# Two recurrent layers with mixture-of-experts on one core: where eps is added to the variance, and where the late steps normalise the next pair

**Trace summary.** The page is one execution under the profiler, slowest core; times in us unless marked ns, Lnnn a source line. Parts: engine busy times, 40 slices in busy tenths (PEclk is TensorE's granted clock), DMA queues, the critical chain, the costliest instruction groups (busy, mean ns, idle before and its releaser), DMA issues. The chain is left out here.

```text
span 1246.1 us, 25921 instructions
## 1 busy us (share of the span) xinstructions
PE 1124.0 (90%) x8336; PEld 930.8 (75%) x8336; DVE 926.4 (74%) x3340; ACT 822.9 (66%) x1982; POOL 643.1 (52%) x1085
## 2 busy tenths in 40 slices
PE   6999999998999999999999948988989888599993
PEld 4888887777777777777777735767767776499993
DVE  6888877777767777777777646888888887378773
ACT  4787786465565666666666626878778787377771
POOL 6777772311231545454545433566565653357875
PEclk9999999999999999999999978999999999799997
DMA  5543432411220222222222223353443432456761
GB/s 173 199 131 123 163 122 103 145 62 62 104 92 27 45 42 44 47 41 49 41 51 39 34 55 88 120 160 113 154 127 134 153 121 86 148 171 215 241 216 55
DMA packets 131734, 133.82 MB, mean 107 GB/s; under 512 B 17654, under 2 KB 110685, under 8 KB 131600
## 3 DMA queue, kind: packets, MB, share of 16 engines
q1 hardware_dynamic: 116176, 103.25, 26.4%
q0 software_dynamic: 14848, 26.77, 8.0%
q10 hardware_dynamic: 576, 2.15, 0.5%
HBM read 67.89 MB, written 62.13 MB: 104 GB/s over the span
## 5 line engine op out<-in xcount | busy, mean ns | idle before, releaser
L436 POOL DMA_INDIRECT ffn<-big,sidx x64 | 92.3, 1442 | 92.8 <-DMA ffn<-big,sidx 85.4
L613 PE MATMUL ps<-W,big 128*128 128x128 f32 x1024 | 139.8, 280 | 0.0
L1181 DVE TENSOR_REDUCE nmx<-ps 128x2 f32<-128x512 f32 x128 | 82.2, 685 | 72.8 <-PE ps L626 72.5
L613 PEld LDWEIGHTS ps<-W,big 128*128 128x128 f32 x1024 | 124.9, 191 | 12.5 <-issue 10.3
L603 PE MATMUL ps<-big,W 128*128 128x256 f32 x512 | 129.7, 392 | 0.7 <-ACT big L899 0.7
L906 ACT ACTIVATE pr<-ps,nmx 128x256 f32<-128x256 f32 x256 | 117.8, 473 | 7.1 <-DVE nmx L1181 6.9
L2336 POOL DMA_INDIRECT out<-X,io x96 | 103.4, 1077 | 28.3 <-issue 28.3
L899 ACT ACTIVATE big<-ps,COL 128x256 f32<-128x256 f32 x64 | 36.2, 565 | 116.0 <-PE ps L595 116.0
L1189 DVE COPY pT<-ps 128x512 f32<-128x512 f32 x128 | 85.5, 688 | 29.6 <-PE ps L635 28.4
L603 PEld LDWEIGHTS ps<-big,W 128*128 128x128 f32 x512 | 90.5, 194 | 15.3 <-ACT big L899 7.0
L894 ACT ACTIVATE big<-ps,BHS 128x256 f32<-128x256 f32 x256 | 101.3, 497 | 0.5 <-PE ps L603 0.5
(11 more groups left out here) (307 smaller groups left out, 3268.1 us busy)
## 6 DMA issues: line engine op xcount, KB each, us to landing
srt<-big SPq DMA_DIRECT2D x16, 1584.0 KB, 6.3
X<-srt SPq DMA_DIRECT2D x24, 800.0 KB
big<-we SPq DMA_DIRECT2D x16, 768.0 KB, 7.6
big<-we SPq DMA_DIRECT2D x16, 384.0 KB, 3.6
X<-srt SPq DMA_DIRECT2D x24, 256.0 KB
big<-x SPq DMA_DIRECT2D x32, 128.0 KB, 2.7
xw<-X SPq DMA_DIRECT2D x32, 128.0 KB, 2.0
ffn<-big SPq DMA_DIRECT2D x32, 128.0 KB, 2.5
```

Of the source, the lines that this page charges most:

```text
L436: pool.indirect_dma_start(out=ffn0[:, :], out_offset=bass.IndirectOffsetOnAxis(ap=sidx[:, at:at + 1], axis=0), in_=ye[i % 2][half, n // 2, ...
L613: last = pe.matmul(pb[4 + g][:, t * C:(t + 1) * C], hT[:, g, f, t * P:(t + 1) * P], W0[:, p // HALF, 1024 + f * C:1024 + (f + 1) * C], sta ...
L1181: last = dve.tensor_reduce(nmx[:, g, h * TPU:(h + 1) * TPU], pb[2 * g + h].rearrange("p (t k) -> p t k", t=TPU), X_AXIS, ALU.max, negate=True)
```

**Timings so far.**

| what | before |
| --- | --- |
| time, median of 3 runs | 1248.3 us (1247.9 to 1254.5) |
| the profiled execution's span | 1246.1 us |
| TensorE busy | 1124.0 us, 90% |
| VectorE busy | 926.4 us, 74% |
| ScalarE busy | 822.9 us, 66% |
| GpSimd busy | 643.1 us, 52% |
| one late step, from a step's first scatter to the next step's (640.48 to 661.60) | 21.12 us |

**Task.**

```python
x = L0_attn_x                                  # (32, 256, 128)
xn = _layernorm(x, axis=-1)                    # (x - m) / sqrt(v + eps), eps = 1e-5
s = _L0_attn_ref(xn, ...)                      # two transformer layers:
    for i in range(2):
        xl = _ln(x, ln1_g[i], ln1_b[i]); q, k, v = xl @ wq + bq, xl @ wk + bk, xl @ wv + bv   # 2 heads of 64, rotary
        probs = softmax(q k^T / 8); x = x + (probs v) @ wo[i]
        xl2 = _ln(x, ln2_g[i], ln2_b[i]); hid = xl2 @ w1[i] + b1[i]
        x = x + (hid * sigmoid(1.702 * hid)) @ w2[i]
g = _silu(_L0_ffn_ref(xn, ...))                # 64 experts, 8 for each token, and a shared one
x = x + s * g
xn = _layernorm(x, axis=-1)
s = _L1_attn_ref(xn, ...)                      # linear attention, 16 heads
g = _silu(_L1_ffn_ref(xn, ...))                # 32 experts, 1 for each token, and a shared one
return x + s * g
```

**Patch.** The buffers of `bn_stats` are twelve numbers wide instead of six. The upper six are set once to a second, constant group with a count of 0, a mean of 0 and a sum of squares of 128 times eps, so that `bn_aggr` over all twelve gives the variance with eps already in it. GpSimd's addition of eps and the drain after it go, in the late first norms and in all second norms; the power alone is left. (Step 0 to 15's own first norms keep six numbers and their addition, as they use the variance twice.)

In late steps the first norm of the next pair moves into the middle of the step: the statistics between the rotary products (`heads_of`) and the row maxima (`largest`), the power between the step's first two scatters on GpSimd (experts 2 and 3 of the group before), and the scaling, in two halves, between the copies of the transposed probabilities (`turned`).

```diff
-        st1 = early([P, 2, 2 * TPU, 6])
+        st1 = early([P, 2, 2 * TPU, 12])
-        st2 = early([P, 2, TPU, 6])
+        st2 = early([P, 2, TPU, 12])
...
                     def front_late(f):
                         pool.wait_ge(s["stats1"], f + 1)
-                        pool.tensor_tensor(ve1[:, 0, 0, :], mv1[:, 0, :, 1], EPS4[:, :], ALU.add)
-                        pool.drain()
-                        pool.tensor_tensor(rs1[:, 0, 0, :], ve1[:, 0, 0, :], MHALF4[:, 0:2 * TPU], ALU.pow)\
+                        pool.tensor_tensor(rs1[:, 0, 0, :], mv1[:, 0, :, 1], MHALF4[:, 0:2 * TPU], ALU.pow)\
                             .then_inc(s["rstd1"], 1)
 
                     def norm2(n, g):
                         pool.wait_ge(s["stats2"], 2 * n + g + 1)
-                        pool.tensor_tensor(ve2[:, g, :], mv2[:, g, :, 1], EPS4[:, 0:TPU], ALU.add)
                         pool.tensor_scalar(nm2[:, g, :], mv2[:, g, :, 0], -1.0, None, ALU.mult)
-                        pool.drain()
-                        pool.tensor_tensor(rs2[:, g, :], ve2[:, g, :], MHALF4[:, 0:TPU], ALU.pow)
+                        pool.tensor_tensor(rs2[:, g, :], mv2[:, g, :, 1], MHALF4[:, 0:TPU], ALU.pow)
                         pool.drain()
...
                     def rstd2(n, g):
                         pool.wait_ge(s["stats2"], 2 * n + g + 1)
-                        pool.tensor_tensor(ve2[:, g, :], mv2[:, g, :, 1], EPS4[:, 0:TPU], ALU.add)
-                        pool.drain()
-                        pool.tensor_tensor(rs2[:, g, :], ve2[:, g, :], MHALF4[:, 0:TPU], ALU.pow).then_inc(s["rstd2"], 1)
+                        pool.tensor_tensor(rs2[:, g, :], mv2[:, g, :, 1], MHALF4[:, 0:TPU], ALU.pow).then_inc(s["rstd2"], 1)
...
                         if i:
                             scatter(i - 1, 2)
+                        for f in fronts(n):
+                            front_late(f)
+                        if i:
                             scatter(i - 1, 3)
...
                             rstd2(n, 0)
                             rstd2(n, 1)
-                            for f in fronts(n + 1):
-                                front_late(f)
                             scatter(i, 0)
                             gathers(i + 2)
                             scatter(i, 1)
...
-                                last = dve.bn_aggr(mv1[:, k, t, :], st1[:, k, t, :])
+                                last = dve.bn_aggr(mv1[:, k, t, :], st1[:, k, t, 0:12 if f >= HALF else 6])
...
-                    def z1_late(f):
-                        dve.wait_ge(s["rstd1"], f - HALF + 1)
-                        for t in range(2 * TPU):
+                    def z1_late(f, units=(0, 1)):
+                        if 0 in units:
+                            dve.wait_ge(s["rstd1"], f - HALF + 1)
+                            dve.wait_ge(s["zT1"], f)
+                        for t in range(TPU * units[0], TPU * units[-1] + TPU):
                             last = dve.tensor_scalar(z1[0][:, t, :], rows_of(f, t), mv1[:, 0, t, 0:1],
                                                      rs1[:, 0, 0, t:t + 1], ALU.subtract, ALU.mult)
-                        last.then_inc(s["z1"], 1)
+                        if 1 in units:
+                            last.then_inc(s["z1"], 1)
...
                             heads_of(n, 0)
                             heads_of(n, 1)
+                            for f in fronts(n):
+                                stats(n, rows_of)
                             largest(n, 0)
                             largest(n, 1)
...
                             turned(n, 0)
-                            turned(n, 1)
+                            for f in fronts(n):
+                                z1_late(f, [0])
+                            turned(n, 1, [0])
+                            for f in fronts(n):
+                                z1_late(f, [1])
+                            turned(n, 1, [1])
                             attended(n, 0)
...
                             z2_late(n, 0)
                             moments(1)
-                            rows_ahead(n + 1)
                             z2_late(n, 1)
-                            z1_ahead(n + 1)
 
                     stats(-1, rows_of)
+                    for a in (st1, st2):
+                        dve.memset(a[:, :, :, 6:12], 0.0)
+                    dve.drain()
+                    for a in (st1, st2):
+                        dve.memset(a[:, :, :, 8], P * EPS)
...
-                    rows_ahead(HALF)
-                    z1_ahead(HALF)
```

More of the change, by code:

```diff
@@ L207, in mixed_layers @@
         nm1, rt1 = (early([P, 2, 2 * TPU]) for _ in range(2))
-        nm2, ve2, rs2 = (early([P, 2, TPU]) for _ in range(3))
+        nm2, rs2 = (early([P, 2, TPU]) for _ in range(2))
         root, less = (early([P, HALF, 2 * TPU]) for _ in range(2))
@@ L486, in _ @@
                             norm2(n, g)
-                    for f in fronts(HALF):
-                        front_late(f)
                     for n in range(HALF, FR + 1):
@@ L986, in stats @@
                             for t in range(2 * TPU):
-                                dve.bn_stats(st1[:, k, t, :], src(f, t))
+                                dve.bn_stats(st1[:, k, t, 0:6], src(f, t))
                         dve.drain()
@@ L1213, in moments @@
                         for t in range(TPU):
-                            dve.bn_stats(st2[:, g, t, :], R[:, g, t, :])
+                            dve.bn_stats(st2[:, g, t, 0:6], R[:, g, t, :])
                         dve.drain()
@@ L1281, in step @@
                             dve.tensor_scalar(W0[:, 1, 1024:1536], W0[:, 1, 1024:1536], 1.0 / GELU, None, ALU.mult)
[L1283 to L1290, removed]
                     def step_late(n):
```

**Predicted.** The prediction took TensorE to bound late steps, busy 20.57 of 21.10 us. A new loop would add 0.9 to 1.5 us in 14 steps, 12 to 20 us less some 2 us, giving 1260 us, range 1246 to 1270.

**Effect.** New time over old: 1.0168, so slower.

| | before | after |
| --- | --- | --- |
| time, median of 4 runs each | 1249.0 us (1247.9 to 1254.5) | 1270.25 us (1270.02 to 1273.22) |
| ratio, with its 95% interval | | 1.0168 [1.0145, 1.0191] |
| span of the profiled execution | 1246.1 us | 1268.4 us |
| mean late step, from the queries of step 17 to those of step 31 (14 steps) | 21.04 us | 22.34 us |

A forecast was written before the change was run, and what follows sets the result against it.

The forecast's parts named there:

- the loop: Late steps: scatter, GpSimd's power, VectorE's scaling and copies, TensorE's attention; step grows 0.9 to 1.5 us; slower chance 0.68.
- TensorE sets the pace of the late steps: Late steps: TensorE busy 20.57 of 21.10 us, so freeing VectorE or GpSimd gives back at most about half a microsecond.
- The back half: End of a late step: gives back 0.34 us from the dropped addition and up to 0.6 us from a late power.
- some 2 us for the first late step and the waits that go: Taken off the 12 to 20 us of loss: some 2 us at the first late step and from waits that vanish.
- the case in which the kernel gets faster: Late steps: power never holds VectorE up, half a microsecond gained in each of 15, about 1240 us; faster chance 0.12.

**Why the time came out 10 us above the forecast, with the loop as foreseen.**

The forecast was 1260 us, 1246 to 1270, slower; the measured time is 1270.25 us, a quarter of a microsecond above the range. The direction and the mechanism were right. One term was mis-sized, and one, the end of the layers, was not in the sum.

The main cause of the slowdown is GpSimd's order in the late steps. The change puts the power for the next pair's first norm behind a scatter that itself waits for a landing, and puts VectorE's scaling, which needs this power, ahead of two copies that TensorE needs. TensorE's attention of the second sequence then waits 1.59 us in one late step looked at closely, and attention waits 27.5 us over the whole kernel where it was 3.0 us. With the power alone moved ahead of that scatter, all else as changed, the late step fell from 22.34 to 20.84 us and the kernel took 1249.75 us, a ratio of 1.0006 [0.9987, 1.0026] to the kernel before.

Point by point:

- The forecast said that TensorE sets the pace of the late steps, so that freeing VectorE or GpSimd gives back at most about half a microsecond a step. Right. With eps in the statistics and the old order the step fell from 21.04 to 20.67 us, and the kernel took 1246.66 us, ratio 0.998 [0.996, 1.0001].
- It summed a loop of the scatters, the power, the scaling and the copies, by which a step grows by 0.9 to 1.5 us, 12 to 20 us in 14 steps. Right: 1.30 us a step and 18.2 us, of which 14.6 us fell in the thirteen steps at full clock (1.1 us each) and 3.6 us in the one before them, which had a stretch at the lower clock. The loop's parts came out too. From the end of the second norm's power to the start of the second sequence's attention it summed 14.3 us (638.70 to 653.0), and the trace has 14.4 (654.92 to 669.29). The back half gave back what was summed: from the end of the second projection (651.13 after, 655.24 before) to the end of the second norm's power (654.92; 659.82) it now takes 3.79 us instead of 4.58, so 0.79 us comes back, where up to 0.94 was expected.
- It took off some 2 us for the first late step and the waits that go. This term was mis-sized: the two together gave back 1.0 us. The first late step went the other way, by 2.0 us. Its queries took 3.60 us instead of 1.97, with a granted clock of 0.57 in that stretch. The waits that go gave more: 3.0 us came back after step 31's queries. There, in the kernel before, a drain behind a scatter held one power 2.24 us, as this row of its timeline shows, and the change takes that drain away. The drain is not all of the 3.0 us: twelve products behind this power took 4.97 us before and 3.86 us after, as the clock was at its lower level for longer there before (granted clock 0.50 from 726 to 730 us).

```profile
726.22 0.71 POOL L397 TENSOR_TENSOR big<-big,MHALF 128x2 f32<-128x2 f32 x1 [2.24 <-DMA ffn<-big,sidx]
```

- Not in the sum at all: 4.9 us at the end of the layers, where GpSimd's closing drain takes 7.56 us instead of 0.2. With one drain put back in each late step, at a place where GpSimd waits anyway, it took 0.13 us and the kernel 1264.81 us. This term alone is half of the 10 us between the forecast and the time.
- The forecast also stood low in its own sum. 1248.3 us and 12 to 20 us, less 2, is 1258 to 1266 us; 1260 leaves about 14 us for the 14 steps, which took 18.2. That is most of the other half.
- It named, as the case in which the kernel gets faster, to about 1240 us, that the power never holds VectorE up. With the power moved ahead of the scatter that condition is met, but a step is 0.20 us under the one before rather than 0.5, and the kernel took 1249.75 us, with the same closing drain of 7562 ns in it. TensorE still waits 0.31 us there for the copies, between which the scaling stands. With the first norm left at the end of the step and eps in the statistics the step was shorter still (20.67 against 20.84 us), so no run shows a gain from the new place of the first norm.

The clock has a share of its own, a small one in the changed kernel. In the step after the first late one, after a wait of 2.35 us, one attention took 1.42 us instead of 1.08 and the products behind it 1.23 and 1.87 us instead of 0.72 and 1.16, so the step took 24.4 us where those after it took 22.2. With the new order and the old addition and drain the waits were about 3.7 us, products behind them ran at half speed in most steps, and the kernel took 1326.74 us: eight products took 1.97 us there and 1.08 us in the changed kernel. The Trainium skill ("TensorE: Matmul & The Clock Gate", section "What's actually happening") has two clocks, 2.4 GHz for a busy TensorE and 1.2 GHz for an idle one; the 1.97 us against 1.08 us for the same eight products agree with it. Why the first late step's queries fell to the lower level here and not in the profile before, with the same short waits ahead of them, stays open: the other kernels with a part of the change show it too (3.12 to 3.60 us), with one profile each.

**What to carry to other kernels.**

An in-order queue that waits for a landing is a bad place for a short instruction that another engine's critical work hangs on; put that instruction ahead of the wait, where the queue has nothing else to do. Before moving work into an idle gap of one engine, close the loop on paper: add up the queue of the engine that feeds it over one whole step, and compare with the pacing engine's step. When the drains of a queue that issues transfers are removed, look at the end of the block as well as at the step: here 4.9 us were lost there.

**What the runs showed of the hardware that was not expected.**

A drain on GpSimd behind a scatter holds the queue until shortly after the scatter has landed. The scatter at 659.74 in the kernel with the new order alone landed 3.04 us after its start, and the one at 653.20 in the kernel before 3.06 us after. The next instruction behind the drain started 3.38 us after the scatter in the kernel with the new order alone (659.74 to 663.12) and 3.43 us in the kernel before (653.20 to 656.63), which explains the 0.94 us that one power came late there. Without the drain a power started 2.08 us after the scatter (650.06 to 652.14, eps in the statistics alone; 0.68 us of it was a wait for VectorE's statistics), and 1.01 us after it in the changed kernel (641.99 to 643.00).

With no drain in the late steps, the closing one is long. It took 7562 ns in all three kernels without a drain there, to the nanosecond, 126 ns with one in each step, and 205 ns in the two kernels with several. It began after the last scatter had landed (landed at 752.01, drain from 752.2 in the changed kernel). What GpSimd does in that time no trace here shows; that the steps' drains do it in small parts is argued from these six durations.
